# Two-layer graph network on one core: four turned banks, an attention step ordered anew, ten staged chunks for three

### What is the reference?

```python
h = relu(layernorm(x))
# layer 0: attention over the edges of a target and its self loop
x_l, x_r = h @ W_l + b_l, h @ W_r + b_r
m = leaky_relu(x_l[s] + x_r[d], 0.2)
e = einsum('ehc,hc->eh', m, att)
alpha = softmax of e over the edges of each target d
x = x + segment_sum(alpha * x_l[s], d) + bias
# layer 1: filtered messages
h = relu(layernorm(x))
W = (ssp(edge_attr @ Wf1 + bf1) @ Wf2 + bf2) * edge_weight
agg = segment_sum((h @ W_in)[dst] * W, src)
x = x + ssp(agg @ Wo1 + bo1) @ Wo2 + bo2
# ssp(z) = softplus(z) - log 2
```

### Which lines change?

- Dense stage: turned tiles have four banks (0 to 3), one for each quad, in place of two, and the products move to banks 6 and 7. TensorE now puts the product of quad q of the group before ahead of the turning of quad q of this group.
- The edge lists are turned into banks 4 and 5, the third after the first has been copied.
- Attention stage, VectorE: the sums of chunk t+3 (were t+2) come ahead of the addition of the output, the statistics of a pair of chunks are made one step earlier, and their shifts after the edge maximum.
- Attention stage, ScalarE: the source norms of chunk t+1 come right after the two turned copies, ahead of the exponentials; the inverse deviation moves to even steps.
- Attention stage, TensorE: the target rows of chunk t+1 are turned at the end of step t, behind the last score product and ahead of the next output products; the source rows directly after the first products.
- Ten chunks in place of three are gathered and staged through DRAM beside the dense stage, and so no longer gathered in the attention stage.

```diff
--- before.py
+++ after.py
@@ -47,7 +47,7 @@
 EARLY = (2, 1)
 DEPTH = 24
 GSEM = 4
-STAGED = 3
+STAGED = 10
 
 ALU = mybir.AluOpType
 ACT = mybir.ActivationFunctionType
@@ -772,10 +772,10 @@
 
             def index_columns():
 
-                dve.wait_ge(index_turned, 4)
                 for i in range(3):
+                    dve.wait_ge(index_turned, 2 + i)
                     dve.tensor_copy(index[:, :].rearrange("p (c i) -> p c i", i=12)[:, :, 4 * i:4 * i + 4],
-                                    bank[4 + i][:, 0:4 * NC].rearrange("p (j c) -> p c j", j=4)).then_inc(index_ready, 1)
+                                    bank[4 + i % 2][:, 0:4 * NC].rearrange("p (j c) -> p c j", j=4)).then_inc(index_ready, 1)
                 dve.wait_ge(index_ready, 3)
                 dve.wait_ge(pool_setup, 4)
                 dve.tensor_copy(dump[:, :], dump_i[:, :])
@@ -804,7 +804,7 @@
                 dve.wait_ge(d_mm, QUADS * g + q + 1)
                 if q == 0 and not (isinstance(g, int) and g < RN):
                     dve.wait_ge(x1_stored[slot % RN], 16 * (RX // RN * m + slot // RN))
-                dve.tensor_tensor(d_x1[slot % RN][:, q * 512:(q + 1) * 512], bank[2 + q % 2][:, :],
+                dve.tensor_tensor(d_x1[slot % RN][:, q * 512:(q + 1) * 512], bank[6 + q % 2][:, :],
                                   d_x[slot][:, q * 512:(q + 1) * 512], ALU.add).then_inc(d_x1_ready, 1)
 
             def statistics_d(g, slot):
@@ -875,8 +875,8 @@
             def step_a(t):
                 s = t % 2
                 o = 1 - s
-                pair = (t + 1) // 2
-                paired = t % 2 == 1 and t + 1 < NC
+                pair = (t + 2) // 2
+                paired = t % 2 == 0 and t + 2 < NC
                 mid = 1 <= t <= NC
                 back = t >= 2
                 if mid:
@@ -897,14 +897,14 @@
                         dve.wait_ge(run_carry, (t + 1) // 2)
                     dve.wait_ge(run_scan, t)
                     dve.tensor_tensor(a_q[:, :], bank[5][:, :], a_run[:, r:r + C], ALU.subtract).then_inc(score_dif, 1)
+                if t + 3 < NC:
+                    sums_a(t + 3)
                 if back:
                     dve.wait_ge(out_turned, t - 1)
                     if t >= 6:
                         dve.wait_ge(end_stored[s], 16 * ((t - 6) // 2 + 1))
                         dve.wait_ge(early_scattered[s], 16 * EARLY[s] * ((t - 6) // 2 + 1))
                     dve.tensor_tensor(a_xo[(t - 2) % 4][:, :], bank[6 + s][:, :], a_xd[(t - 2) % DEPTH][:, :], ALU.add).then_inc(x1_ready, 1)
-                if t + 2 < NC:
-                    sums_a(t + 2)
                 if paired:
                     statistics(dve, stat_e[pair % 2], 4 * TILES, six, sumdif, sq, var, pair, pair + 1)
                 if mid:
@@ -912,8 +912,6 @@
                     dve.wait_ge(exp_down, t)
                     dve.scalar_tensor_tensor(out=a_dec[:, :], in0=a_down[:, :], scalar=1.0, in1=a_keep[o][:, 0:C],
                                              op0=ALU.min, op1=ALU.mult).then_inc(decay, 1)
-                if paired:
-                    shifts(dve, stat_e[pair % 2], 4 * TILES, rstd, shift, pair + 1)
                 if mid:
                     dve.wait_ge(exp_abs, t)
                     dve.wait_ge(decay, t)
@@ -929,6 +927,8 @@
                     dve.wait_ge(v_copied, t + 1)
                     dve.scalar_tensor_tensor(out=a_u[:, :], in0=bank[2][:, :], scalar=cols[:, 3:4], in1=a_nv[s][:, :],
                                              op0=ALU.add, op1=ALU.max).then_inc(edge_max, 1)
+                if paired:
+                    shifts(dve, stat_e[pair % 2], 4 * TILES, rstd, shift, pair + 1)
                 if mid:
                     dve.wait_ge(weighted, t)
                     dve.tensor_tensor_scan(a_sum[o][:, :], a_dec[:, :], a_pv[:, :], 0.0 if t == 1 else a_sum[s][:, C - 1:C],
@@ -942,6 +942,7 @@
             sums_a(1)
             statistics(dve, stat_e[0], 4 * TILES, six, sumdif, sq, var, 0, 1)
             shifts(dve, stat_e[0], 4 * TILES, rstd, shift, 1)
+            sums_a(2)
             for i in range(RN):
                 dve.wait_ge(x1_stored[i], 16 * in_slot[i])
             for t in range(NC + 2):
@@ -1108,7 +1109,7 @@
                         act.wait_ge(d_turned, c + 1)
                         if not (isinstance(c, int) and c < 2):
                             act.wait_ge(d_mm, c - 1)
-                        act.activation(turned[q % 2][:, :], bank[q % 2][:, :], ACT.Relu).then_inc(d_relu, 1)
+                        act.activation(turned[q % 2][:, :], bank[q][:, :], ACT.Relu).then_inc(d_relu, 1)
                     if front:
                         for j in range(4 * q, min(4 * q + 4, J_ACT)):
                             last = act.activation(d_n[slot % RN][:, j * F:(j + 1) * F], d_x[slot][:, j * F:(j + 1) * F], ACT.Relu,
@@ -1159,6 +1160,8 @@
                     act.activation(a_hs[:, :], bank[0][:, :], ACT.Copy)
                     act.wait_ge(turned_dst, t + 1)
                     act.activation(a_hd[t % 3][:, :], bank[1][:, :], ACT.Relu).then_inc(h_dst, 1)
+                if ahead:
+                    norms_src(t + 1)
                 if mid:
                     act.wait_ge(score_dif, t)
                     act.activation(a_abs[:, :], a_q[:, :], ACT.Abs).then_inc(abs_dif, 1)
@@ -1171,13 +1174,11 @@
                     if t >= 1:
                         act.wait_ge(score_mm, t)
                     act.activation(a_us[:, :], bank[2][:, :], ACT.Relu, bias=cols[:, 3:4]).then_inc(self_relu, 1)
-                if ahead and t % 2:
-                    inverse_deviation(act, stat_e[(t + 1) // 2 % 2], 4 * TILES, var, log_var, rstd, (t + 1) // 2 + 1)
+                if t % 2 == 0 and t + 2 < NC:
+                    inverse_deviation(act, stat_e[(t + 2) // 2 % 2], 4 * TILES, var, log_var, rstd, (t + 2) // 2 + 1)
                 if front:
                     act.wait_ge(v_mm, t + 1)
                     act.activation(a_nv[s][:, :], bank[3][:, :], ACT.Copy).then_inc(v_copied, 1)
-                if ahead:
-                    norms_src(t + 1)
                 if mid:
                     act.wait_ge(den_scan, t)
                     act.activation(a_log[:, :], a_den[o][:, :], ACT.Ln, bias=1.0).then_inc(den_log, 1)
@@ -1311,26 +1312,35 @@
                 pe.matmul(bank[7][:, 0:F], bo1_all[:, :], wo2[:, :], start=True, stop=True).then_inc(index_turned, 1)
                 pe.wait_ge(parts, 1)
 
+            def turn_list(i, to):
+                for j in range(TILES):
+                    last = pe.transpose(to[:, j * NC:(j + 1) * NC], (rawf[:, 0, :], gather_f[:, :], scatter_f[:, :])[i][0:NC, j * P:(j + 1) * P],
+                                        ident[0:NC, 0:NC])
+                last.then_inc(index_turned, 1)
+
             def turn_lists():
 
                 pe.wait_ge(keep_ready, 3)
-                for i, a in enumerate((rawf[:, 0, :], gather_f[:, :], scatter_f[:, :])):
-                    for j in range(TILES):
-                        last = pe.transpose(bank[4 + i][:, j * NC:(j + 1) * NC], a[0:NC, j * P:(j + 1) * P], ident[0:NC, 0:NC])
-                    last.then_inc(index_turned, 1)
+                turn_list(0, bank[4])
+                turn_list(1, bank[5])
+
+            def turn_last_list():
+
+                pe.wait_ge(index_ready, 1)
+                turn_list(2, bank[4])
 
             def d_turn(g, slot, q):
                 c = QUADS * g + q
                 pe.wait_ge(d_norm_act, QUADS * g + q + 1)
                 if q == QUADS - 1:
                     pe.wait_ge(d_norm_dve, g + 1)
-                if not (isinstance(c, int) and c < 2):
-                    pe.wait_ge(d_relu, c - 1)
-                turn_tiles(bank[q % 2], d_n[slot % RN][:, q * 512:(q + 1) * 512]).then_inc(d_turned, 1)
+                if not (isinstance(c, int) and c < QUADS):
+                    pe.wait_ge(d_relu, c - 3)
+                turn_tiles(bank[q], d_n[slot % RN][:, q * 512:(q + 1) * 512]).then_inc(d_turned, 1)
 
             def d_multiply(g, q):
                 c = QUADS * g + q
-                to = bank[2 + q % 2]
+                to = bank[6 + q % 2]
                 if not (isinstance(c, int) and c < 2):
                     pe.wait_ge(d_x1_ready, c - 1)
                 pe.matmul(to[:, :], ones3[:, 0:P], bias_d3[:, :, :].rearrange("k j f -> k (j f)"), start=True, stop=False)
@@ -1340,33 +1350,39 @@
                                      start=False, stop=(j == 3))
                 last.then_inc(d_mm, 1)
 
-            def step_d(g, slot, first=False):
-                d_turn(g, slot, 0)
-                for q in range(1, QUADS):
-                    d_turn(g, slot, q)
-                    if first and q == 1:
-                        output_bias()
-                    d_multiply(g, q - 1)
-                d_multiply(g, QUADS - 1)
+            def step_d(g, slot, front=True, back=True):
+                for q in range(QUADS):
```

(35 more changed lines are left out.)

### What did one profiled run look like?

One profiled execution on the slowest core, in us unless ns is written; L12 is line 12 of the kernel. 1 busy time (PEld: TensorE's weight loads), 2 busy tenths in 40 slices (PEclk: granted clock), 3 DMA queues, 4 the chain that ended last, 5 costly groups with the idle time before them and its releaser, 6 DMA issues. The chain is left out here.

```text
span 3307.1 us, 58816 instructions
## 1 busy us (share of the span) xinstructions
PE 2522.8 (76%) x16674; PEld 1750.3 (53%) x16674; DVE 2457.6 (74%) x6275; ACT 2219.7 (67%) x4901; POOL 1894.8 (57%) x1615
## 2 busy tenths in 40 slices
PE   6788887787777777877786777777777777758777
PEld 4566664343444344433445555555556555657777
DVE  7567766777777777777887878777778777647665
ACT  6677776667777777776775555555555555459887
POOL 2444542666666666666625788777777777710000
PEclk9899999889999999998998899989998988879998
DMA  7666773333333333333335666666666666589998
GB/s 243 239 235 236 250 251 107 107 119 116 111 125 113 112 125 113 117 120 107 111 107 111 121 115 119 115 118 112 118 111 118 115 119 116 101 306 420 426 411 309
DMA packets 319563, 549.55 MB, mean 166 GB/s; under 512 B 134976, under 2 KB 211252, under 8 KB 281762
## 3 DMA queue, kind: packets, MB, share of 16 engines
q1 hardware_dynamic: 223698, 443.78, 40.5%
q0 software_dynamic: 95760, 104.58, 16.5%
HBM read 319.40 MB, written 237.48 MB: 168 GB/s over the span
## 5 line engine op out<-in xcount | busy, mean ns | idle before, releaser
L670 POOL DMA_INDIRECT sum_dram<-b_sum,b_at x392 | 639.5, 1631 | 191.7 <-issue 108.6
L585 POOL DMA_INDIRECT a_xs<-in_x,index x380 | 398.1, 1048 | 189.9 <-issue 114.7
L594 POOL DMA_INDIRECT a_xd<-in_x,index x380 | 401.0, 1055 | 175.9 <-issue 115.1
L1462 PE MATMUL bank<-b_rows,b_same 128*128 128x128 bf16 x4704 | 311.2, 224 | 58.7 <-issue 57.9
L603 POOL DMA_INDIRECT x_dram<-a_xo,index x147 | 153.4, 1044 | 291.7 <-DVE a_xo L905 235.6
L1462 PEld LDWEIGHTS bank<-b_rows,b_same 128*128 128x128 bf16 x4704 | 278.1, 100 | 76.1 <-issue 74.4
L658 POOL DMA_INDIRECT x_dram<-b_xo,sidx x245 | 255.9, 1045 | 93.0 <-issue 84.5
L1339 PE MATMUL bank<-wl,turned 128*128 128x128 f32 x1568 | 248.1, 306 | 67.0 <-ACT turned L1111 33.5
L1114 ACT ACTIVATE d_n<-d_x,stat_d_shift,stat_d_rstd 128x128 f32<-128x128 f32 x686 | 283.5, 486 | 0.2 <-DVE stat_d_shift L706 0.2
L1495 PE MATMUL bank<-wo,f_ssp_out 128*128 128x128 f32 x1568 | 231.2, 294 | 67.5 <-DVE f_ssp_out L1060 66.0
L1395 PE MATMUL bank<-a_hd,wlr 128*128 128x512 f32 x196 | 133.5, 768 | 186.5 <-issue 99.5
(11 more groups left out here) (192 smaller groups left out, 6838.2 us busy)
## 6 DMA issues: line engine op xcount, KB each, us to landing
d_x<-in_x SPq DMA_DIRECT2D x49, 1024.0 KB
x_dram<-d_x SPq DMA_DIRECT2D x49, 1024.0 KB
out<-d_x SPq DMA_DIRECT2D x49, 1024.0 KB, 10.4
sum_dram<-zero SPq DMA_DIRECT2D x48, 1024.0 KB
d_x<-x_dram SPq DMA_DIRECT2D x45, 1024.0 KB, 14.2
d_n<-sum_dram SPq DMA_DIRECT2D x25, 1024.0 KB, 11.9
x_end_dram<-a_xo SPq DMA_DIRECT2D x98, 256.0 KB
b_x<-x_end_dram SPq DMA_DIRECT2D x98, 256.0 KB
```

The costliest lines, as they stand in the source:

```text
L585: pool.indirect_dma_start(a_xs[t % DEPTH][:, j * F:(j + 1) * F], None, x, column(t, j)).then_inc(gathered[t % GSEM], 16)
L594: pool.indirect_dma_start(a_xd[t % DEPTH][:, j * F:(j + 1) * F], None, x, column(t, TILES + j)).then_inc(gathered[t % GSEM], 16)
L670: pool.indirect_dma_start(sum_dram, bass.IndirectOffsetOnAxis(ap=b_at[s][:, j:j + 1], axis=0), b_sum[s][:, j * F:(j + 1) * F], None, compu ...
L1462: last = pe.matmul(bank[6][:, i * F:(i + 1) * F], b_same[s][:, j, i * P:(i + 1) * P], b_rows[s][:, part, j * F:(j + 1) * F], start=(j == 0 ...
```

### What were the times without the change?

| | |
|---|---|
| time, median of 3 runs | 3303.8 us (3300.7 to 3316.49) |
| span of the profiled execution | 3307.1 us |
| granted TensorE clock, mean | 0.912 |
| busy: PE, DVE, ACT, POOL | 76%, 74%, 67%, 57% |
| busy us in 300:500 us (dense stage): PE, DVE, ACT, POOL | 164.9, 140.4, 157.9, 99.6 |
| busy us in 1000:1400 us (attention stage): PE, DVE, ACT, POOL | 315.3, 311.9, 283.7, 271.2 |
| DMA busy share: 300:500, 1000:1400 | 0.70, 0.36 |

### What did the forecast say?

No engine was taken as the attention stage's bound; hand-over between engines filled the rest. Gains of 83 us (attention) and 20 us (dense), less 10 us for traffic, summed to 93 us: 3211 us expected, between 3145 and 3275.

### What happened to the run time?

The edit cost 2.1% of the run time.

The changed kernel takes 3365.9 us (median; 3351.3 to 3387.7) against 3296.3 us for the kernel before, measured beside it: 1.021 times as long, with a 95% interval of 1.018 to 1.024. The prediction was 3211 us.

A forecast was written before the change was run, and what follows sets the result against it.

The forecast's parts named there:

- The step without a disturbance: Attention stage: about 10.2 us for a step without a stall, VectorE then tightest, against 10.8 us between such products before.
- Taking 0.85 us from each of 98 steps, 83 us: Attention stage: the new order, with some of the wait for statistics gone, saves 0.85 us a step, 83 us in all.
- the 9.6 us of work: Attention stage: TensorE and VectorE had about 9.6 us of work in a 12.2 us step; the rest was hand-over.
- The wait before the product with a_hd: Attention stage: largest hand-over, 100.5 us over 49 steps, 2.05 us each; turning target rows ahead of output products shortens it.
- Four turned banks, 20 us gained: Dense stage: four banks end the wait of ScalarE's turned copies for TensorE, 0.4 us for each of 49 groups.
- The 56 gathers moved from the attention to the dense stage, 10 us lost, nothing gained: Dense stage: 56 further gathers cost GpSimd about 70 us, fitting its waiting time; added traffic costs 10 us.
- The way in which it could end slower: Staging makes GpSimd late for the first chunks and blocked turning keeps TensorE idle: 3340 us; slower had chance 0.05.
- GpSimd late through its staging, 50 us: Slower case: staging stores each hold up the next gather, making GpSimd late for the first chunks, 50 us.
- TensorE blocked, 0.3 us a step: Slower case, attention stage: the blocked turning keeps TensorE idle, 0.3 us a step.

### Why was the prediction wrong?

The forecast was 3211 us, the changed kernel took 3365.9 us against 3296.3 us before. The main cause is the new order of the attention stage beside GpSimd's gathers, and of this order VectorE's part is enough. With ten staged chunks in both (gathered beside the dense stage and kept in DRAM), 97 steps of this stage took 1081.6 us in the order before and 1178.8 us in the new one, 97 us more. With the source norms and both turnings put back on ScalarE and TensorE, and only VectorE's part left (the sums of chunk t+3 ahead of the addition of the output, and the statistics a step earlier, beside the four banks of the dense stage), they took 1210.2 us. That kernel took 1.024 times as long as the kernel before, while the order before with ten staged chunks took 0.993 times.

How it costs. While GpSimd issued gathers one after another, TensorE's signals reached the other engines late. In the dense stage of the changed kernel a product that the profile ends at 262.24 us released VectorE and ScalarE at 273.8 us, with no engine at work but GpSimd; the profile's end of a product is modelled, so whether the product or only its signal was late is open. With the gathers of the attention stage left out in both orders (the chunks then work on rows left in the buffers), no wait of that kind was left, and the new order took 941.3 us against 979.3 us. With gathers and ten staged chunks, such waits (the profile lists them as ending "remote", as it finds no instruction that ended just before) added up to 207 us in 600 us of the new order and 73 us of the order before. The granted clock of TensorE was about the same in these 600 us, 0.95 and 0.96. Why the new order loses more is not shown to the end. The sum of these waits doesn't rank the kernels: it was 119 us with VectorE's part alone, whose steps were the longest of the three. Longer runs of GpSimd aren't it either: the longest in these 600 us had 15 instructions in the new order and 23 in the order before. What the traces show is that VectorE's addition of the output ends 2.2 us after the subtraction a_q (median of the steps) where it ended 0.6 us after it. GpSimd waits for this addition before its scatters and the gathers behind them, and it waited 135 us for it in these 600 us of the new order against 66 us in the order before with ten staged chunks. With three staged chunks the order before had 72 us of this wait and yet steps of 12.2 us, so its length alone doesn't set the time. GpSimd so pauses longer and at another point of the step, and its next run may lie over other signals. That this shift is the link, and not the earlier statistics, was not tested alone and stays open.

The Trainium skill, "Perfetto Trace Analysis", section "Summary: the profiler window per engine type", says that the profile's end of a TensorE instruction is an estimate and that the way of its semaphore is hidden. By that rule TensorE can look finished and idle while others still wait for it, and the trace agrees: VectorE stood still for 11.5 us behind a product that looked done. The Trainium skill's "SBUF — State Buffer", section "Who interferes with whom", says that a DMA never contends with a compute engine. What in a gather holds the signal up, its transfer or GpSimd's work to issue it, no run here tells, so none agrees or disagrees with that rule. One row narrows it: in the message stage of the kernel before (1850 to 2850 us) GpSimd was busy for 780 us with scatters and adds, in runs of mostly 13 with 0.3 us between, and such waits came to 18.7 us in all. The chain of engines is another one there, so this doesn't settle it.

Point by point:

- The step without a disturbance. I forecast 10.2 us against 10.8 us, by the durations of single instructions. Without gathers it is 9.70 us against 10.10 us. The direction was right, though both steps are shorter than I had them, and the gain is 0.4 us a step.
- Taking 0.85 us from each of 98 steps, 83 us. This is the step of the prediction that failed. It added to the 0.6 us of those durations another 0.25 us for waits for the statistics, which no row gave, and took all of it as a gain beside the gathers too. A step of the order before took 12.2 us with three staged chunks, 11.15 us with ten and 10.1 us with no gathers. Of the 2.6 us between the 12.2 us and the 9.6 us of work, which I read as hand-over that a better order would shorten, 2.1 us thus came with the gathers, and the waits that they brought are those for TensorE's late signals, listed as waits that end "remote". The new order lost more by them than it gained. With three staged chunks the term was a loss of 60 us, with ten one of 97 us.
- The wait before the product with a_hd. It fell from 100.5 to 28.5 us in 49 steps, as forecast. But the waits before the other products of the step grew, 88 us before the three score products alone, where it had been 9 us. The step as a whole took as long as before (12.15 us against 12.24 us), so what this wait gave back was waited for elsewhere.
- Four turned banks, 20 us gained. ScalarE's waits for the turning did go (16.2 us in 250 us before), but the stage didn't end earlier: at 531.8 us with three staged chunks, against 521.7 us for the kernel before. With ten it ended between 590 and 602 us in five kernels with the four banks, and at 597 and 601 us in two without them. No gain can be seen within that spread.
- The 56 gathers moved from the attention to the dense stage, 10 us lost, nothing gained. In the new order the move took 68 us in the dense stage and gave 69 us in the attention stage, nothing in sum. In the order before, the move cost 75 us in the dense stage and gave 106 us back in the attention stage, and the kernel ran 0.7% faster. Both sides were mis-sized. I took the idle time of GpSimd in both stages for slack. How long it gathers without a pause counts as well: with the same gathers in runs of 20 or 22 in place of 4 or 6 the dense stage ended 147 us later, and with runs of 2 to 4 it ended 18 us earlier.
- The way in which it could end slower. I named GpSimd late through its staging, 50 us, and TensorE blocked, 0.3 us a step. The first was real in the dense stage (a run of 38 instructions after the staging, with waits of 11.5 and 29.9 us), but the attention stage gave it back. TensorE's own wait for the target norms was small (20.2 us in 49 steps). The 3340 us that I gave for this case don't follow from its two terms: 50 us and 29 us (0.3 us in 98 steps) on top of the forecast are 3290 us, on top of the kernel before 3383 us.

### What carries over to other kernels?

Where GpSimd gathers beside a chain of TensorE, VectorE and ScalarE, count its pauses as part of the chain's time: compare undisturbed with disturbed steps before pricing an order of instructions, since an order that wins 0.4 us a step alone lost 1.0 us a step beside gathers. Pace gathers finely, a few at a time, and don't let a backlog run off in one go: in the kernel before, waiting for each quad in place of each group was worth 0.6% by itself. And when a change has two parts in two stages, ask for the stages' extents first: the staging was a gain of 0.7% in the order before, and in the new order it gave nothing (1.021 times the kernel before with it, 1.018 without).

### What did the runs show of the hardware?

- TensorE's signals to VectorE and ScalarE came late during unbroken runs of gathers, by 11.5 and 29.9 us in a run of 38 instructions. With the gathers left out, every recorded update of TensorE's semaphores between 800 and 1400 us came within 0.02 us of the profiled end of its instruction, in both orders; with them, 102 of 245 came over 1.5 us behind it in the new order and 26 of 214 in the order before with ten staged chunks. The waits of VectorE for such signals in the dense stage were 28.8, 71.4 and 193.9 us for runs of 2 to 4, mostly 4 to 6, and about 20 gathers.
- The signal mostly came within the run's last gathers or shortly after its end. In the dense stage of the kernel before, 17 of the 23 waits of this kind over 1.5 us ended 1.3 to 3.3 us after the end of a run, and 4 in its last three gathers. The wait of 29.9 us ended at 305.9 us, 4.7 us after GpSimd's last gather ended; but the one of 11.5 us ended with over 20 gathers of the same run still to come.
- A gather had 0.94 to 1.0 us of GpSimd's time and 0.3 us before the next, so that eight of them make a run of about 10 us, as long as an undisturbed step of the attention stage.
